# W_ada multiplied with silu on TensorE between the turns of x, and the third W1 quarter loaded behind bias tile 13

### What does this kernel compute?

```python
x   = rotate(x, theta, phi)                      # components of each four
emb = silu(sin_emb(timestep)) @ W_ada + b_ada    # W_ada: 512 x 1024
scale, shift = split(emb, 2)
x = layernorm(x) * (1 + scale) + shift
q, k, v = x @ Wq + bq, x @ Wk + bk, x @ Wv + bv
probs = softmax(mask(q @ k.T / sqrt(32) + attention_bias))   # bias: 16 x 512 x 512
x = x + (probs @ v) @ Wo + bo
h = layernorm(x) * g2 + beta2
x = x + gelu2(h @ W1 + b1) @ W2 + b2             # W1: 512 x 2048, W2: 2048 x 512
# then an adapter with expert 128 x 128, a layer norm and a 2-D stencil
```

### What does the change do?

The loads of W_ada move ahead of the first slices of Wq and Wk, and Wv ahead of bias tile 0. The sums of W_ada on ScalarE and VectorE go; TensorE multiplies each quarter of W_ada by its column of silu (four times eight one-column products, before two times eight) between the transposes of x. The warm-up products are 16 ahead and 10 behind, before 46 ahead and 16 between. The roundings of the first Wq and Wk slices come behind the third normalised tile, the first mask conversion behind the modulated x, and GpSimd's first split of Wk waits for `cond`. The third quarter of W1 is loaded behind bias tile 13, before behind tile 15.

```diff
@@ -186,7 +186,7 @@
 SLOT_V, SLOT_QW, SLOT_KW, SLOT_X = range(4)
 
 
-WARM_UP = (46, 0, 4, 8, 4, 0)
+WARM_UP = (16, 10)
 
 
 def attention(nc, a, shared, h):
@@ -237,7 +237,6 @@
         x_in, rot = (probs[:, n:n + T, :].rearrange("p a b -> p (a b)").rearrange("p (i c t f) -> p i c t f", i=2, c=4, t=HX)
                      for n in (SLOTS_X, SLOTS_ROT))
         full = probs[:, SLOTS_FULL:SLOTS_FULL + DT, :]
-        ada_sums = full.rearrange("p a b -> p (a b)").rearrange("p (i n) -> p i n", i=2)
 
         normed, divisors = [probs[:, j, :] for j in range(T)], [probs[:, T + j, 0:P] for j in range(T)]
         raw_v, raw_k = (p[:, :, :, :].rearrange("p a b c -> p a (b c)") for p in probs_t)
@@ -256,7 +255,6 @@
         v_in, x_landed, mask_landed = sem("v_in"), [sem(f"x_landed{i}") for i in range(2)], sem("mask_landed")
         bias_landed = [sem(f"bias_landed{i}") for i in range(SLOTS)]
         zeroed, consts, chain, waved = sem("zeroed"), sem("consts"), sem("chain"), sem("waved")
-        ada_scaled, ada_summed = sem("ada_scaled"), sem("ada_summed")
         cond_summed, cond_made, cond_chain = sem("cond_summed"), sem("cond_made"), sem("cond_chain")
         turned_x, rotated = sem("turned_x"), sem("rotated")
         stats_made, rstd_chain, rstd_made, negated = sem("stats_made"), sem("rstd_chain"), sem("rstd_made"), sem("negated")
@@ -347,13 +345,13 @@
                 sp.dma_start(columns[:, :], a["columns"]).then_inc(table_in, 16)
                 for i in range(2):
                     sp.dma_start(x_in[:, i, :, :, :].rearrange("p c t f -> p (c t f)"), a["x"][:, i, :]).then_inc(x_landed[i], 16)
+                for k in range(DT):
+                    sp.dma_start(w_ada[:, k, :], a["L1_cond_W_ada"][k * P:(k + 1) * P]).then_inc(ada_in[k], 16)
                 for which, (out, name) in enumerate(((raw_q, "wq"), (raw_k, "wk"))):
                     sp.dma_start(out[:, 0, :], a[name][:, 0, :]).then_inc(first_in[which], 16)
-                for k in range(DT):
-                    sp.dma_start(w_ada[:, k, :], a["L1_cond_W_ada"][k * P:(k + 1) * P]).then_inc(ada_in[k], 16)
                 sp.dma_start(mask_in[:, :, :], by_rows(a["mask"])).then_inc(mask_landed, 16)
+                sp.dma_start(raw_v, a["L1_cond_Wv"].rearrange("(t p) n -> p t n", p=P)).then_inc(v_in, 16)
                 load_bias(0)
-                sp.dma_start(raw_v, a["L1_cond_Wv"].rearrange("(t p) n -> p t n", p=P)).then_inc(v_in, 16)
                 sp.dma_start(rows[:, :, :], a["attention_rows"].partition_broadcast(P)).then_inc(rows_in, 16)
                 sp.dma_start(raw_q[:, 1:, :], a["wq"][:, 1:, :]).then_inc(rest_in[0], 16)
                 sp.dma_start(raw_k[:, 1:, :], a["wk"][:, 1:, :]).then_inc(rest_in[1], 16)
@@ -363,12 +361,11 @@
                         load_w1(0)
                     if s == 6:
                         sp.dma_start(wo[:, :, :], a["L1_cond_Wo"].rearrange("(t p) n -> p t n", p=P)).then_inc(wo_in, 16)
-                    if s == 8:
-                        load_w1(1)
+                    if s in (8, 13):
+                        load_w1(1 if s == 8 else 2)
                     if s == 10:
                         sp.dma_start(shared.ids[:, :], a["expert_ids"].partition_broadcast(P)).then_inc(shared.expert_in, 16)
                         sp.dma_start(shared.experts[:, :, :], a["experts_t"]).then_inc(shared.expert_in, 16)
-                load_w1(2)
                 load_w1(3)
                 sp.wait_ge(shared.w1_split[2], DT)
                 sp.dma_start(shared.raw[:, :, :], a["L1_cond_W2"][0:D].rearrange("(t p) n -> p t n", p=P)).then_inc(shared.w2_in[0], 16)
@@ -418,6 +415,7 @@
                 for t in range(T):
                     inverse_deviation(t)
                 pool.wait_ge(first_rounded, 2)
+                pool.wait_ge(cond_made, 1)
                 g_.tensor_tensor(wk[1][:, 0, :], raw_k[:, 0, :], wk[0][:, 0, :].bitcast(F32), ALU.subtract).then_inc(first_split_k, 1)
                 pool.wait_ge(x_hi, 1)
                 pool.wait_ge(x_full_v, 3)
@@ -490,12 +488,6 @@
                         v.bn_stats(stats[:, t, :], x1[:, t, :]).then_inc(stats_made, 1)
                         dve.wait_ge(stats_made, 2 * t + 1)
                         v.bn_aggr(moments[:, t, :], stats[:, t, :]).then_inc(stats_made, 1)
-                for i in range(2):
-                    k = HX * i + 1
-                    dve.wait_ge(ada_in[k], 16)
-                    dve.wait_ge(ada_scaled, i + 1)
-                    v.scalar_tensor_tensor(ada_sums[:, i, :], w_ada[:, k, :], silu[:, k:k + 1], ada_sums[:, i, :], ALU.mult,
-                                           ALU.add).then_inc(ada_summed, 1)
                 dve.wait_ge(first_rounded, 1)
                 v.scalar_tensor_tensor(wq[1][:, 0, :], raw_q[:, 0, :], DH ** -0.5, wq[0][:, 0, :].bitcast(F32),
                                        ALU.mult, ALU.subtract).then_inc(first_split_q, 1)
@@ -742,19 +734,14 @@
                         nc.scalar.activation(rot[:, i, 2 * c:2 * c + 2, :, :].rearrange("p c t f -> p (c t f)"),
                                              x_in[:, i, 2 * c:2 * c + 2, :, :].rearrange("p c t f -> p (c t f)"),
                                              ACT.Identity, scale=waves[:, 0, HT + c:HT + c + 1]).then_inc(turned_x, 1)
-                for which, (w, source, scale) in enumerate(((wq, raw_q, DH ** -0.5), (wk, raw_k, 1.0))):
-                    act.wait_ge(first_in[which], 16)
-                    nc.scalar.activation(w[0][:, 0, :], source[:, 0, :], ACT.Identity, scale=scale).then_inc(first_rounded, 1)
                 for t in range(T):
-                    if t in (0, HX):
-                        act.wait_ge(waved, 3)
-                        act.wait_ge(ada_in[t], 16)
-                        nc.scalar.activation(ada_sums[:, t // HX, :], w_ada[:, t, :], ACT.Identity, scale=silu[:, t:t + 1]).then_inc(ada_scaled, 1)
-                    if t == HX:
-                        convert_mask(0)
                     act.wait_ge(mean_made, t + 1)
                     nc.scalar.activation(x1[:, t, :], x1[:, t, :], ACT.Identity, scale=rstd[:, t:t + 1],
                                          bias=shifted_mean[:, t:t + 1]).then_inc(x_normal, 1)
+                    if t == HX:
+                        for which, (w, source, scale) in enumerate(((wq, raw_q, DH ** -0.5), (wk, raw_k, 1.0))):
+                            act.wait_ge(first_in[which], 16)
+                            nc.scalar.activation(w[0][:, 0, :], source[:, 0, :], ACT.Identity, scale=scale).then_inc(first_rounded, 1)
                 act.wait_ge(cond_made, 1)
                 act.wait_ge(x_turned, T)
                 for k in range(DT):
@@ -765,6 +752,7 @@
                 nc.scalar.activation(full[:, 1, :], ps_s[1][:, :], ACT.Identity, scale=cond[:, 0, 1:2],
                                      bias=cond[:, 1, 1:2]).then_inc(x_full_a, 1)
                 nc.scalar.preload_act_table_set("exp_and_others")
+                convert_mask(0)
                 act.wait_ge(v_in, 16)
                 for half in (slice(0, HX), slice(HX, T)):
                     nc.scalar.activation(wv[0][:, half], raw_v[:, half], ACT.Identity).then_inc(v_rounded, 1)
@@ -969,20 +957,31 @@
                 pe.wait_ge(shared.ident_made, 3)
                 keep_warm(WARM_UP[0])
 
-                for j in range(T):
-                    keep_warm(WARM_UP[1 + j])
+                def condition_from(k):
+
+                    pe.wait_ge(waved, 3)
+                    pe.wait_ge(ada_in[k], 16)
+                    for m in range(2 * DT):
+                        last = nc.tensor.matmul(ps_cond[:, m:m + 1], w_ada[:, k, m * P:(m + 1) * P], silu[:, k:k + 1],
+                                                start=(k == 0 and m == 0), stop=(k == LAST and m == 2 * DT - 1))
+                    if k == LAST:
+                        last.then_inc(cond_summed, 1)
+
+                def turn_x(j):
                     pe.wait_ge(x_normal, j + 1)
                     for k in range(DT):
                         last = nc.tensor.transpose(ps_s[k][:, j * P:(j + 1) * P], x1[:, j, k * P:(k + 1) * P], ident[:, :])
                     last.then_inc(x_turned, 1)
+
+                condition_from(0)
+                condition_from(1)
+                turn_x(0)
+                condition_from(2)
+                turn_x(1)
+                condition_from(LAST)
+                turn_x(2)
+                turn_x(LAST)
                 keep_warm(WARM_UP[-1])
-                pe.wait_ge(shared.ident_made, 5)
-                for i in range(2):
-                    pe.wait_ge(ada_summed, i + 1)
-                    for m in range(2 * DT):
-                        last = nc.tensor.matmul(ps_cond[:, m:m + 1], ada_sums[:, i, m * P:(m + 1) * P], ones[:, :],
-                                                start=(i == 0 and m == 0), stop=(i == 1 and m == 2 * DT - 1))
-                last.then_inc(cond_summed, 1)
```

### Where does the old version spend its time?

The page is one execution under the profiler, slowest core; times in us unless marked ns, Lnnn a source line. Parts: engine busy times, 40 slices in busy tenths (PEclk is TensorE's granted clock), DMA queues, the critical chain, the costliest instruction groups (busy, mean ns, idle before and its releaser), DMA issues. The chain is left out here.

```text
span 303.6 us, 5511 instructions; the slowest of 8 cores (297.5 to 303.6 us)
## 1 busy us (share of the span) xinstructions
PE 272.2 (90%) x2063; PEld 209.9 (69%) x2078; DVE 204.3 (67%) x463; ACT 154.5 (51%) x306; POOL 99.2 (33%) x109
## 2 busy tenths in 40 slices
PE   7888999896999998619888899999999998999893
PEld 7886778674776775316555599888888876787531
DVE  4937457467587579157886790769886399475794
ACT  3646479576577676225666252576475031323313
POOL 1531302999956533210330130000000006472860
PEclk9996899999799999966999999999999999999998
DMA  6999998848547333850400001995235200100103
GB/s 136 341 334 271 294 342 261 269 151 266 152 138 279 141 139 140 228 190 0 140 0 2 2 0 26 207 315 163 71 126 208 105 0 0 38 18 19 36 2 138
DMA packets 14186, 43.18 MB, mean 142 GB/s; under 512 B 1336, under 2 KB 1860, under 8 KB 11856
## 3 DMA queue, kind: packets, MB, share of 16 engines
q1 hardware_dynamic: 14160, 42.83, 44.8%
HBM read 41.75 MB, written 1.05 MB: 141 GB/s over the span
## 5 line engine op out<-in xcount | busy, mean ns | idle before, releaser
L706 ACT ACTIVATE at_probs<-at_probs,at_neg_max 128x512 f32<-128x512 f32 x64 | 46.0, 720 | 36.5 <-DVE at_neg_max L561 36.1
L894 PE MATMUL at_ps_p<-padded,at_probs 128*128 128x128 f32 x256 | 36.8, 284 | 14.1 <-DVE at_probs_t L571 13.3
L894 PEld LDWEIGHTS at_ps_p<-padded,at_probs 128*128 128x128 f32 x256 | 31.7, 147 | 24.5 <-ACT at_probs L706 16.0
L1047 PE MATMUL shared<-h_hi,weights 128*128 128x512 f32 (+1 forms) x152 | 42.0, 361 | 0.3 <-PEq L327 0.3
L1546 PE MATMUL ff_acc<-weights,ff_act_hi 128*128 128x512 f32 x128 | 42.0, 409 | 0.0
L401 POOL TENSOR_TENSOR at_probs<-at_probs,at_masked_add 128x512 f32<-128x512 f32 x28 | 32.5, 1186 | 25.5 <-DMA at_probs<-in_fside_Bx16xSxS 25.5
L561 DVE CUSTOM_DVE_ANT_0 at_probs<-shared,at_probs 128x512 f32<-128x512 f32 x48 | 31.5, 686 | 13.3 <-PE shared L877 6.7
L839 PE MATMUL at_ps_m<-weights 128*128 128x512 f32 x108 | 29.9, 419 | 1.4 <-ACT weights L763 1.4
L1047 PEld LDWEIGHTS shared<-h_hi,weights 128*128 128x128 f32 x152 | 27.1, 189 | 5.0 <-issue 0.5
L716 ACT COPY at_probs_t<-at_ps_p 128x512 f32<-128x512 f32 x47 | 26.2, 579 | 7.2 <-PE at_ps_p L894 7.2
L1546 PEld LDWEIGHTS ff_acc<-weights,ff_act_hi 128*128 128x128 f32 x128 | 23.4, 189 | 6.1 <-issue 1.4
(11 more groups left out here) (255 smaller groups left out, 552.6 us busy)
## 6 DMA issues: line engine op xcount, KB each, us to landing
at_probs<-in_fside_Bx16xSxS SPq DMA_DIRECT2D x16, 1024.0 KB, 7.0
raw<-in_L_cond_W SPq DMA_DIRECT2D x4, 1024.0 KB, 8.5
at_w_ada<-in_L_cond_W_ada SPq DMA_DIRECT2D x4, 512.0 KB, 9.9
at_raw_b<-in_L_cond_W SPq DMA_DIRECT2D x2, 1024.0 KB, 11.0
ff_raw<-in_L_cond_W SPq DMA_DIRECT2D x2, 1024.0 KB, 6.1
at_probs<-in_x SPq DMA_DIRECT2D x2, 512.0 KB, 6.0
at_probs_t<-in_L_cond_Wv SPq DMA_DIRECT2D x1, 1024.0 KB, 16.3
at_rows<-in_attention_rows SPq DMA_DIRECT2D x1, 1024.0 KB, 18.2
```

The lines of the kernel that those rows point to most:

```text
L706: nc.scalar.activation(tile_of(s, head), tile_of(s, head), ACT.Exp, scale=-1.0, bias=neg_max[s % 2][:, head:head + 1], accum_out=sums[s % ...
L894: last = nc.tensor.transpose(ps_p[u % 2][:, t * P:(t + 1) * P], tile_of(s, head)[:, t * P:(t + 1) * P], ident[:, :])
L1047: last = nc.tensor.matmul(shared.banks[i % SCORE_BANKS][:, tokens], lhs, rhs, start=(k == 0 and tokens.start == 0), stop=(k == len(pairs) ...
```

### What were the times without the change?

| | us |
|---|---|
| median of 3 runs | 307.33 (305.74 to 308.04) |
| the profiled execution: its time | 305.36 |
| its span, slowest core (core 2) | 303.6 |
| spans of the eight cores | 299.7, 303.0, 303.6, 299.7, 302.3, 297.5, 301.3, 301.5 |
| PE busy in the span | 272.2 (90%) |
| DVE / ACT / POOL busy | 204.3 / 154.5 / 99.2 |
| PE busy from 120 to 130 and from 130 to 135 us | 5.97 and 0.00 |

### What happened to the run time?

The kernel now needs 3.1% less time.

The kernel takes 0.969 of the time of before (95% interval 0.962 to 0.975): 297.5 us against 306.9 us. One thing must be known to read the numbers from here on: in 13 of the 15 executions of the three kernels that have the new head (four of the six of the full change, which took 311.7 to 313.7 us), and in 3 of the 16 of the two that have the old one, some cores or all ran at a granted clock of 0.81 from about 35 to 195 us, so the two times above are of executions without it. Such cores are left out wherever core spans are given; the kept ones had a mean granted clock above 0.93.

The account below looks back on a forecast made before the run. Every engine waits for one thing in each place: cond and the turned x at the head, W1's third quarter in attention's tail. 307.3 + 5 (head) - 9.9 (wait) - 1.5 (slow clock) = 301 us, range 292 to 306.

Parts of the forecast that it names:

- The wait in attention would go, and nothing would replace it: Tail of attention: W1's third quarter arrives some ten microseconds before use, removing 9.9 us; the fourth should not become the wait.
- the prediction's case for a slower kernel: TensorE slow through head into projections (+10 us), fourth quarter or bias 14 restoring most stall: about 311 us; slower 0.07.
- 9.9 us for that wait: Tail of attention: VectorE's 9.89 us idle for W1's third quarter is removed by loading it behind bias tile 13.
- 1.5 us for the slow clock behind it: Behind the wait in attention, TensorE restarts at half clock; removing this saves about 1.5 us.
- TensorE at the lower clock while it multiplies W_ada: Head: after idling until 11 us, weight loads take 0.216 us instead of 0.114, so 64 cost 13.8 us.
- +5 us for the head: Head: x ready 4 us later, ten warm-up products follow, full-clock projections return part; about +5 us in all.
- 4 us later than before: Head: x ready near 29 us, against ACT starting the modulated x at 25.05 us before.
- the four turns between the products: Head: the turns of x on TensorE at the lower clock take about 4.5 us.
- The fifth microsecond: Head: step from x 4 us later to +5 us, with ten warm-up products behind x and full-clock projections returning part.
- The gain of the slowest may be smaller: Attention wait: other cores may have a shorter stall than the profiled one, so the slowest core's gain may be smaller; unsized.

### Why was the prediction right in its direction and too small in its size?

The forecast was 301 us, range 292 to 306, with faster at 0.78: it took a gain of 9.9 + 1.5 us from the load of W1's third quarter and a loss of 5 us at the head. Measured were 297.5 us, where the kernel before took 306.9, a ratio of 0.969 (0.962 to 0.975). The cause of the gain is the load of W1's third quarter. With only that load moved from behind bias tile 15 to behind tile 13, and everything else as before, the kernel took 296.7 us, ratio 0.968 (0.963 to 0.974). The rest of the change, the new way to make the scale and shift at the head, gives nothing and costs 1 to 2 us. Means per core below are over the cores of the profiled executions that ran free of a granted clock of 0.81: all eight before, four after.

- **The wait in attention would go, and nothing would replace it: right.** On core 1 the load was issued at 121.4 us and is now issued at 108.2 us, against a use at about 125 us. VectorE's wait for it, 5.6 to 9.9 us before, is gone on all eight cores. Bias tiles 14 and 15 and the fourth quarter, which the prediction's case for a slower kernel had arriving late, cost VectorE no wait.
- **9.9 us for that wait: too large for a mean core.** This was the longest wait among the eight; their mean is 7.5 us. Each is the time that the load took from issue to use, 7.5 to 11.8 us, less the 1.9 us (2.2 on one core) by which it was issued ahead of the need.
- **1.5 us for the slow clock behind it: half of that.** The prediction gave no working for it. From the rounding of the quarter to the first feed-forward product the cores took 49.6 us before and 48.9 us after. Weight loads behind the wait took 0.216 us on core 2, so the clock was low there, but VectorE, busy for 5.00 of the 5 us from 130 to 135 us after the change, probably sets the pace for part of the time; no run tests that.
- **TensorE at the lower clock while it multiplies W_ada: right.** The clock was 0.50 from 10 to 13 us on, until 29 to 32 us, with 0.221 us per weight load (0.216 forecast). With 38 warm-up products ahead in place of 16, which fill the idle stretch, the first 32 one-column records took 3.63 us on core 0, where they took 6.96 on core 1 of the full change, and x was ready at 25.7 us in place of 28.0. The Trainium skill (TensorE: Matmul & The Clock Gate, What's actually happening) has the array's clock follow how busy it has recently been, 1.2 GHz after idling and 2.4 GHz after work. The trace agrees for the idle stretch from 7 to 12 us on core 1 and the drop at 11.5 us; it does not for the 15 us behind it, in which TensorE's records leave no gap and the clock stays at 0.50.
- **+5 us for the head: this is the step that failed.** The first scores start 1.6 us later, not 5 (38.8 against 37.1 us in the mean). Three things were mis-sized. "4 us later than before" was reckoned from 25.05 us on core 2, whose head was among the earliest; the eight cores start the modulated x between 24.9 and 30.0 us, 26.5 in the mean, since the transfers at the start land at different times (the last quarter of W_ada was taken up at 17.1 us on core 2 and at 19.7 us on core 4). And x was ready at 28.0, not 29 us: the four turns between the products were put at 4.5 us and took 3.4. That makes x 1.5 us later, not 4. The fifth microsecond had no working: what the warm-up products behind x cost (projections start 3.3 us after x's first modulation, before 0.9) and what the full clock gives back (7.4 us from first projection to first scores, before 9.7) cancel to within 0.2 us.
- **"The gain of the slowest may be smaller": wrong.** The mean span fell by 6.6 us, from 301.1 to 294.5, but the time, set by the slowest core, by 9.4 us. The wait was longest where the transfer was slowest, whether the core was late or not, so it also spread the cores: from 297.5 to 303.6 us before, 290.3 to 294.8 us with the W1 load moved alone.

Had the head been put at +1.6 and the wait and its clock at 7.5 + 0.7, the sum would be 307.3 - 6.6 = 300.7 us. That is hardly another number than 301: the terms that were too large, +5 and -11.4, nearly cancelled, and that the forecast was no further off is in part luck. Of the 3.2 us to the measured time, 0.4 are the median of before, 306.9 with one more run; the rest goes to the slowest core's larger share, as far as the runs show.

### What carries over to other kernels?

When loads share one queue in order, look at what each load waits for before it can be issued, not only at its own readiness: here a buffer that was free at 95 us got its load issued at 121 us, because the load stood behind two that waited for ring slots; ahead of these two it went out at 108 us. A load that is tied in this way to the kernel's own progress moves with it, so making the part ahead later doesn't hide the wait. Work moved to TensorE behind a stretch in which it idles is to be priced at both clocks: here a weight load took 0.221 us in place of 0.114, and x waited for it. Size a term by all cores: the slowest core's profile shows the longest wait and not the typical start.

### What did the runs show of the hardware?

After the full change TensorE was busy all the time from 15 to 28 us, with one-column products and their weight loads and the transposes of x, and the granted clock stayed at 0.50. With 38 warm-up products ahead in place of 16 the clock of core 0 was at 1.00 when the one-column products began at 12.9 us, and it fell to 0.50 at 17.5 us while they ran, with no gap in TensorE's records; on the eight cores it fell between 15.2 and 17.5 us. It rose again in the ten warm-up products of 128 columns: 0.58 from 26 to 28 us, 1.00 from 28 to 30 us.

The same 1 MB load (W1's third quarter, before the change) took 7.5 to 11.8 us from issue to use on the eight cores of one execution.

A granted clock between the two levels also showed: in the profiled execution with 38 warm-up products all eight cores had a mean of 0.88, and core 0 stood at 0.81 from 33 to 195 us. In the profiled execution of the full change the level took cores 2, 3, 6 and 7 and left 0, 1, 4 and 5. These are the spans and mean clocks of the four cores of one die:

```profile
core 0: 294.4 us, clock 0.964
core 1: 295.7 us, clock 0.964
core 2: 309.8 us, clock 0.874
core 3: 309.7 us, clock 0.874
```

In all 16 executions with this level it came on cores in pairs (0 and 1, 2 and 3, 4 and 5, 6 and 7), on one pair or more, and a pair at 0.81 took some 15 us longer than its neighbours in the rows above. The Trainium skill (TensorE: Matmul & The Clock Gate, Seeing it yourself) tells of a peak-current limit that takes a whole die to 81.2% once three of its cores run dense matmuls. The level agrees with the rows; the whole die does not, as cores 0 and 1 kept their clock beside 2 and 3. How many cores must coincide was not tested, nor whether the new head, which was in 13 of the 16 executions with this level, brings it on. For the use of the change that question weighs more than its gain: the four of its six executions that had the level took 311.7 to 313.7 us, and with the W1 load moved alone none of four had it.
